# Spreading the source numbers of an edge list with TensorE products instead of broadcast loads

**Profile.** One profiled execution on the slowest core, in us unless ns is written; L12 is line 12 of the kernel. 1 busy time (PEld: TensorE's weight loads), 2 busy tenths in 40 slices (PEclk: granted clock), 3 DMA queues, 4 the chain that ended last, 5 costly groups with the idle time before them and its releaser, 6 DMA issues.

```text
span 8982.5 us, 280463 instructions
## 1 busy us (share of the span) xinstructions
PE 7086.5 (79%) x71517; PEld 5869.0 (65%) x71518; DVE 5794.7 (65%) x20464; ACT 3743.7 (42%) x11486; POOL 6053.4 (67%) x8200
## 2 busy tenths in 40 slices
PE   2788888888557777777778886888888888588887
PEld 2555555555446666666667886777767777577777
DVE  5777777777675555555555666578755688655887
ACT  5555555555342222222224556510045200356996
POOL 2777777777347777777774445777757777677773
PEclk5555555555565555555658898999999999799999
DMA  3455555543412222222225556965659755697555
GB/s 109 141 152 154 152 152 154 152 125 92 44 43 65 66 66 66 66 65 66 66 63 155 158 153 220 307 180 156 145 160 306 216 156 155 132 307 247 155 155 96
DMA packets 862015, 1261.27 MB, mean 140 GB/s; under 512 B 223555, under 2 KB 685597, under 8 KB 861823
## 3 DMA queue, kind: packets, MB, share of 16 engines
q1 hardware_dynamic: 553968, 697.48, 25.3%
q0 software_dynamic: 229664, 550.49, 24.4%
q10 hardware_dynamic: 78320, 12.56, 0.8%
HBM read 762.51 MB, written 497.41 MB: 140 GB/s over the span
## 4 chain that ended last, share of the span: by engine, by line
issue 29%; POOL 15%; PE 15%; DVE 13%; DMA 13%; SPq 7%; DVEq 6%; ACT 1%; POOLq 1%; ACTq 0%
PE banks L973 12%; POOL rows_dram L702 10%; DMA G<-table,idx_st 6%; SPq L551 5%; POOL G L617 4%; DMA units_dram<-MD 3%; DVE AGG L1801 2%; DVE S L1791 2%; DVE X L1801 2%; DVE AGG L1466 2%; DMA BIG<-units_dram,idx_u 2%; DVEq L1450 1%; DVEq L1801 1%; DVEq L1804 1%; SPq L546 1%
## 5 line engine op out<-in xcount | busy, mean ns | idle before, releaser
L702 POOL DMA_INDIRECT rows_dram<-H,idx_st x1664 | 1620.6, 974 | 516.3 <-issue 500.1
L617 POOL DMA_INDIRECT G<-table,idx_st x1664 | 1585.1, 953 | 544.9 <-issue 394.1
L626 POOL DMA_INDIRECT BIG<-units_dram,idx_u x1488 | 1490.7, 1002 | 477.1 <-issue 300.1
L973 PE MATMUL banks<-BIG,S 64*128 64x96 f32 x14880 | 1101.6, 292 | 236.1 <-DVE S L1791 198.2
L973 PEld LDWEIGHTS banks<-BIG,S 64*128 64x128 f32 x14880 | 962.7, 199 | 368.7 <-issue 330.9
L973 PE MATMUL banks<-BIG,CT 64*128 64x96 f32 x14880 | 1078.8, 287 | 107.0 <-DVE CT L1791 64.5
L973 PEld LDWEIGHTS banks<-BIG,CT 64*128 64x128 f32 x14880 | 944.5, 195 | 234.7 <-issue 192.4
L789 PE MATMUL banks<-WE,CT 32*128 32x192 f32 x3328 | 788.0, 595 | 382.8 <-DVE Z L1489 360.3
L1801 DVE TENSOR_TENSOR AGG<-AGG,banks 128x96 f32 x2976 | 749.8, 252 | 327.4 <-PE banks L973 70.3
L1279 ACT ACTIVATE MD<-banks 128x384 f32<-128x384 f32 x1488 | 727.1, 490 | 559.7 <-DMA units_dram<-MD 414.7
L789 PEld LDWEIGHTS banks<-WE,CT 32*128 32x128 f32 x3328 | 420.1, 306 | 697.6 <-DVE Z L1489 662.1
(11 more groups left out here) (310 smaller groups left out, 12423.6 us busy)
## 6 DMA issues: line engine op xcount, KB each, us to landing
units_dram<-MD SPq DMA_DIRECT2D x1488, 192.0 KB, 4.0
rows_dram<-blank SPq DMA_DIRECT2D x166, 600.0 KB
BIG<-rows_dram SPq DMA_DIRECT2D x248, 400.0 KB, 3.6
Z<-src_dram SPq DMA_DIRECT2D x279, 256.0 KB, 4.3
BIG<-dst_dram SPq DMA_DIRECT2D x416, 128.0 KB, 3.1
CT<-in_eaT SPq DMA_DIRECT2D x1664, 16.0 KB
G<-table,idx_st POOLq DMA_INDIRECT x1664
rows_dram<-H,idx_st POOLq DMA_INDIRECT x1664, 2.3
```

The source lines that it names most:

```text
L617: return pool.indirect_dma_start(out=G[:, u, 0:width], out_offset=None, in_=src_table, in_offset=bass.IndirectOffsetOnAxis(ap=idx_st[:, u: ...
L626: pool.indirect_dma_start(out=RD[:, r % DR_SLOTS, :], out_offset=None, in_=units_dram, in_offset=bass.IndirectOffsetOnAxis(ap=idx_u[:, par ...
L702: pool.indirect_dma_start(out=rows_dram, out_offset=bass.IndirectOffsetOnAxis(ap=idx_st[:, u:u + 1], axis=0), in_=MSG[:, u, :], in_offset= ...
L973: last = mm(banks_[h][:, 0:F], hot[own, u, :], rows[own, u * rows.shape[1] // UNIT:u * rows.shape[1] // UNIT + F], start=(u == 0), stop=(u ...
```

**Old kernel.**

- median of 3 runs: 9020.38 us (9011.71 to 9029.04)
- profiled execution, its own time: 8984.25 us
- its span: 8982.5 us
- TensorE matmuls busy: 7086.5 us, 79%
- VectorE busy: 5794.7 us, 65%
- ScalarE busy: 3743.7 us, 42%
- GpSimd busy: 6053.4 us, 67%
- mean granted TensorE clock: 0.737 of full speed
- granted clock from 3990 to 4010 us (ranking stage): 0.57
- VectorE's comparison of a group, 128 x 512: 0.48 us, median 0.478 to 0.489 by buffer
- stores of products: 1,488 of 192 KB
- list loads in the profile (spread over partitions): 256 KB each

**Reference program.**

```python
x = layernorm(x + L0(x, edge_index, edge_attr_32, ...))   # gated messages
x = layernorm(x + L1(x, edge_index, edge_weight))         # out[dst] += w * x[src]
x = layernorm(x + L2(x, edge_index, ...))                 # two GCN convolutions
x = layernorm(x + L3(x, edge_weight, src, dst, ...))      # out[dst] += w * x[src], then a linear map

def segment(X, src, dst, w):                              # the core of L1 to L3
    return jax.ops.segment_sum(w[:, None] * X[src], dst, num_segments=X.shape[0])
```

**Change tried.** The source numbers stay on the chip. After the list is written, it is read back once, as bytes, with one batch of four groups on each of 124 partitions, and ScalarE turns it into 16-bit numbers (`SRC_B`). In the expanding stages a TensorE product takes the place of each list load: column `batch` of the identity, repeated 128 times, times the 512 values of the group at hand in all batches, gives the group's 512 source numbers on all 128 partitions, in one of four PSUM banks. VectorE compares from PSUM (float32) instead of from bytes in SBUF. TensorE issues the product for the third group ahead before the matmuls of a group. The list loads of the expanding stages are gone, and SyncE has only the stores there. The semaphore `fold_mm` is merged into `head_pe`, whose counts have names now.

```diff
+        binf = bins[:, :, :].rearrange("p a b -> p (a b)")
+        SRC_B = binf[0:BATCHES, 0:4 * GROUP_ROWS].rearrange("p (k e) -> p k e", k=4)
+        SRC_U8 = binf[0:BATCHES, 4 * GROUP_ROWS:6 * GROUP_ROWS].bitcast(u8).rearrange("p (k e) -> p k e", k=4)
+        cast_bank = [PS[k] for k in (0, 1, 6, 7)]
...
-            def load_src(p, b, k):
-                sp.wait_ge(e_hot, b * 4 + (listed(p) + 4))
-                sp.nop(nofuse=True)
-                sp.dma_start(OHB[k], src_dram[ds(b * (4 * GROUP_ROWS), 4 * GROUP_ROWS)].partition_broadcast(P)).then_inc(s_row[k], 16)
-
             def store_units(p, i, r):
                 sp.wait_ge(e_ev, i * FR + (listed(p) + r + 5))
                 sp.nop(nofuse=True)
                 sp.dma_start(units_dram[ds(i * (FR * UNITS) + r * UNITS, UNITS), 0:UNIT * F], UR[:, r % UR_SLOTS, :]).then_inc(s_ur[r % UR_SLOTS], 16)
 
             def expand_io(p):
-                for b in range(3):
-                    load_src(p, b, b)
-                with sp.Fori(0, SROUNDS - 1) as i:
-                    for b in range(4):
-                        load_src(p, i * 4 + (b + 3), (b + 3) % 4)
-                        for r in range(4 * b, 4 * b + 4):
-                            store_units(p, i, r)
-                for b in range(4):
-                    if b == 0:
-                        load_src(p, SROUNDS * 4 - 1, 3)
-                    for r in range(4 * b, 4 * b + 4):
-                        store_units(p, SROUNDS - 1, r)
+                with sp.Fori(0, SROUNDS) as i:
+                    for r in range(FR):
+                        store_units(p, i, r)
 
             sp.wait_ge(s_norow, 16)
             sp.wait_ge(s_src, 16 * (SGROUPS // 4 + 1))
+            sp.dma_start(SRC_U8, src_dram.rearrange("(b k e) -> b k e", k=4, e=GROUP_ROWS)).then_inc(s_tb, 16)
             for p in (2, 3, 4):
                 sp.wait_ge(x_ready, p)
                 expand_io(p)
...
-                with pe.Fori(0, SROUNDS) as i:
+                def bytes_of(batch, r):
+                    mm(cast_bank[r % 4][:, 0:GROUP_ROWS], ident_b[0:BATCHES, ds(batch, 1)].to_broadcast([BATCHES, P]), SRC_B[:, r % 4, :],
+                       start=True, stop=True).then_inc(src_b, 1)
+
+                pe.wait_ge(x_ready, p)
+                pe.wait_ge(src_ev, SGROUPS // 4 + 5)
+                for r in range(3):
+                    bytes_of(0, r)
+                with pe.Fori(0, SROUNDS - 1) as i:
                     for r in range(FR):
+                        bytes_of(i * 4 + (r + 3) // 4, (r + 3) % FR)
                         group(i, r)
+                for r in range(FR):
+                    if r + 3 < FR:
+                        bytes_of((SROUNDS - 1) * 4 + (r + 3) // 4, r + 3)
+                    group(SROUNDS - 1, r)
...
+            act.wait_ge(s_tb, 48)
+            act_fn(SRC_B, SRC_U8, ACT.Copy).then_inc(src_ev, 1)
...
             def unit_pass(p, between=lambda: None):
                 def hot(i, r):
-                    dve.wait_ge(s_row[r // 4], i * 16 + 16 * (PAIRS // 2 + SROUNDS * (p - 2) + 1))
+                    dve.wait_ge(src_b, i * FR + (listed(p) + r + 1))
+                    row = cast_bank[r % 4][:, 0:GROUP_ROWS]
                     dve.wait_ge(e_mm, i * FR + (listed(p) + r + 1))
-                    v.tensor_scalar(HOT[r % 4].rearrange("p u e -> p (u e)"), OHB[r // 4][:, (r % 4) * GROUP_ROWS:(r % 4 + 1) * GROUP_ROWS],
-                                    part_f[:, 0:1], None, ALU.is_equal).then_inc(e_hot, 1)
+                    v.tensor_scalar(HOT[r % 4].rearrange("p u e -> p (u e)"), row, part_f[:, 0:1], None, ALU.is_equal).then_inc(e_hot, 1)
 
```

More of the change, by code:

```diff
@@ L33 @@
 HI_BINS, COUNTS, TILE_LIST, TILE_ROWS, ROWS_F, DST_BF = range(1, 7)
+PE_W2T, PE_COUNTS, PE_WU, PE_TILES = range(1, 5)
 SROUNDS = SGROUPS // FR
+BATCHES = SGROUPS // 4
 PAIR_GROUPS = 3
@@ L169, in build @@
         eps = sb("eps", [P, 1])
+        banks = ctx.enter_context(nc.psum_tensor("banks", [P, 8, 512], f32))
+        PS = [banks[:, i, :] for i in range(8)]
         Gf = G[:, :, :].rearrange("p a b -> p (a b)")
@@ L258, in build @@
         LOADS = 30
-        banks = ctx.enter_context(nc.psum_tensor("banks", [P, 8, 512], f32))
-        PS = [banks[:, i, :] for i in range(8)]
         seg_bank = [PS[0], PS[1]]
@@ L305, in build @@
         x_ev = sem("x_ev")
-        fold_mm = sem("fold_mm")
+        src_b = sem("src_b")
         fold_ev = sem("fold_ev")
@@ L764, in _ @@
             pe.wait_ge(t0_ev, NB // 2 + T0_SLOTS)
-            nc.tensor.transpose(PS[2][0:F, 0:F + 1], W2a[:, :], ident[0:F + 1, 0:F + 1]).then_inc(fold_mm, 1)
+            nc.tensor.transpose(PS[2][0:F, 0:F + 1], W2a[:, :], ident[0:F + 1, 0:F + 1]).then_inc(head_pe, 1)
             pe.wait_ge(head_ready, COUNTS)
@@ L771, in _ @@
             pe.wait_ge(fold_ev, 1)
-            mm(PS[3][0:F + 1, 0:F], W2T[:, :], U1g[:, :], start=True, stop=True).then_inc(fold_mm, 1)
+            mm(PS[3][0:F + 1, 0:F], W2T[:, :], U1g[:, :], start=True, stop=True).then_inc(head_pe, 1)
             pe.wait_ge(head_ready, TILE_LIST)
@@ L1380, in _ @@
             dve.engine_nop().then_inc(head_ready, 1)
-            dve.wait_ge(fold_mm, 1)
+            dve.wait_ge(head_pe, PE_W2T)
             v.tensor_copy(W2T[:, :], PS[2][0:F, 0:F + 1]).then_inc(fold_ev, 1)
@@ L1385, in _ @@
             step(v.memset(one, 1.0))
-            dve.wait_ge(head_pe, 1)
+            dve.wait_ge(head_pe, PE_COUNTS)
             step(v.tensor_copy(c, PS[6][:, 0:BINS]))
@@ L1407, in _ @@
             dve.engine_nop().then_inc(head_ready, 1)
-            dve.wait_ge(fold_mm, 2)
+            dve.wait_ge(head_pe, PE_WU)
             step(v.tensor_copy(WU[:, :], PS[3][0:F + 1, 0:F]))
-            dve.wait_ge(head_pe, 2)
+            dve.wait_ge(head_pe, PE_TILES)
             step(v.tensor_copy(tp_i[:, :], PS[7][0:2 * TCH, 0:P]))
```

**After the run.** The kernel now needs 4.7% more time.

The changed kernel takes 9447.86 us (median, 9422.65 to 9464.99) against 9017.66 us before: +430 us, a ratio of 1.0473, 95% interval 1.0451 to 1.0495. The forecast was slower too, but by only a fifth of that.

The account below looks back on a forecast made before the run. It took DMA transfers to bound the expanding stages before, TensorE after: 1,488 groups x (0.92 - 0.857) = +94 us, -10 us for earlier starts, a few us for the cast, about +85 us, so 9,105 us, range 9,025 to 9,215.

Parts of the forecast that it names:

- the direction: Whole kernel: slower by about +85 us; chances given were slower 0.76, the same 0.12, faster 0.12.
- the step of the prediction that failed: Each expanding-stage group on TensorE: 0.665 + 0.213 us, plus an estimated 0.04 us for form change, weight load and register arithmetic.
- What bounds the stage before: Expanding stages before the change: DMA transfers set the pace at 306 GB/s, 1,024 KB per batch, 0.857 us per group.
- Where the bound moves: Expanding stages without list loads: TensorE binds, at least 0.665 + 0.213 = 0.878 us per group.
- the comparison from PSUM: VectorE in the expanding stages: reading PSUM (0.49 us before) stays under the 0.92 us per group.
- The small terms: Start of each pass: some 3.5 us sooner without its first load, -10 us; casting the list adds a few us once.
- The base: Expanding stages before the change: 0.857 us per group, from 175 groups in 150 us.
- The rival: Expanding stages: product hides in gaps of group matmuls costing nearer 0.61 us; 0.83 us per group, kernel 8,975 us; faster 0.12.

**Why the direction was right and the size wrong.**

**The main cause.** The kernel became 430 us slower because each of the 1,488 groups in the three expanding stages (the stages that multiply one-hot matrices with the node table) got a product that uses all 128 output columns of the array, put between matmuls that use 64 each. TensorE then needs 0.665 us for the group, 0.213 us for the product's stream, and 0.25 us for going from the one form to the other and back, 1.13 us, where the transfers had set 0.85 us before. With the same product cut into two halves of 64 columns, the 0.25 us were gone: 0.88 us per group, stages of 435 us in place of 560, 9066.15 us in place of 9447.86. With the products issued in twos, so with half the borders, half of it was gone: 1.00 us per group, 9261.57 us. This is the step of the prediction that failed. It added up a group as 0.665 us for its matmuls, 0.213 us for the new product's stream, and 0.04 us for the change of form, the extra weight load and the register arithmetic together, with no row behind the last. That term measured 0.25 us, and with a fixed column in place of the one picked by a register it stayed there (stages of 559.5 to 561.5 us), so it is not the register arithmetic. The missing 0.21 us x 1,488 are 312 us, and the forecast of 9,105 us missed by 343. The direction did not hang on this term: with the product in halves, so without it, the kernel was still 48 us slower than before, a ratio of 1.0055. The Trainium skill, TensorEngine Tiling (Array Packing), section Tiling Modes, Key Properties, states that changing the tiling mode, not just the tile, drains the TensorE. The runs agree in that such a change costs time, 0.25 us for the way there and back at full clock. Whether it is a drain, or that the next weight load no longer runs beside the matmul before it (the group's loads began with its matmuls after the change, and 0.22 us ahead of them with the product in halves), no run separates.

**What bounds the stage before.** The prediction said that the transfers do, at 306 GB/s. The runs bear out that the list loads do: with the list loads taken away and nothing in their place, the stages fell from 421 to 333.5, 347.9 and 338.1 us and the kernel to 8776.72 us, against 9025.17. So the loads were worth some 245 us, and the change did cash that in. The waits agree: before, ScalarE's evictions waited 415 us in all for stores to land and VectorE's comparisons 458 us for list loads, and after the change neither waits for a transfer. No run separates the bytes of the loads from the time until they land; for the bytes speak the DMA engines' 92 to 95% and the landing of a store, 4.0 us before and 1.9 us after. The change paid for that with products that cost TensorE (560 - 340) x 3, some 660 us.

**Where the bound moves.** The prediction named TensorE as what sets the pace once the loads are gone, with 0.665 us for a group alone and 0.213 us for the product. Both terms were right: with the product in halves the parts of a group stand 0.66 and 0.22 us apart, and the sum 0.878 us is the measured 0.88. The granted clock stayed at 1.00 in the windows inside the stages, so the clock is no part of the loss.

**VectorE.** The prediction said that the comparison from PSUM would stay below the period, without a number. It went from 0.48 to 0.75 us. That is indeed below the period, and it had no effect on the time: with the comparison back in SBUF and the products kept, the stages took 560.3 to 561.4 us, the same. With the product in halves VectorE would be next, busy 128 of 150 us.

**The small terms.** For the passes' earlier start, less the cast of the list, about -10 us plus a few was forecast. The earlier start shows at 6 of its 10 us: from the start of the last operation ahead of a pass to the first group matmul it is 3.8, 4.1 and 9.6 us before and 2.1, 1.9 and 7.3 us after. The cast gives it back: ScalarE waited 6.4 us for the bytes and cast them in 1.9 us ahead of the norm, which began 8 us after the last list store in place of 2.6, so some 6 us once. The stages explain 417.5 of the 430 us, and the 12 that remain are less than the runs of one kernel differ by (9422.65 to 9464.99 us). The base was a little off as well: 0.857 us per group from a window where the queues are full, 0.850 over whole stages, worth 10 us.

**The rival** in the prediction, that the product hides in gaps of the group's matmuls at 0.83 us per group, was wrong: the parts add up even with the product in halves (0.88 us), and there are no gaps.

**What to carry to other kernels.**

When an engine is to take over work from a full queue, add up its own pace without the queue, the new stream, and the borders between old and new matmuls. Look at the shapes of the rows: in this kernel 128*64 beside 124*128 meant a change of form that cost 0.25 us there and back, more than the 512 columns themselves (0.213 us). Give the new product the column form of its neighbours, or gather several between two borders. A releaser named in a wait is only the last one to signal: a run with that engine made faster tells whether it was the cause.

**What the runs showed of the hardware.**

- Going from half-width to full-width products costs TensorE 0.15 us and going back 0.10 us, at full clock. Going from float32 to 16 bits within one form costs nothing that can be seen (0.66 and 0.22 us between the starts).
- The cost is nearly the same time at the lower clock. The first groups of the first expanding stage ran at a granted clock of 0.50. The first view is after the change, the second (two groups in a row of 32 records) before it:

```profile
5475.55 0.61 PE L1004 MATMUL banks<-bins,ident_b 124*128 124x512 bf16 x1
5476.09 1.55 PE L1000 MATMUL banks<-G,S 128*64 128x96 f32 x16
5477.57 0.61 PE L1004 MATMUL banks<-bins,ident_b 124*128 124x512 bf16 x1
```

```profile
5450.41 2.83 PE L1006 MATMUL banks<-G,S 128*64 128x96 f32 x32 [52.65 <-DVE S L1849]
5453.03 1.75 PE L1006 MATMUL banks<-G,CT 128*64 128x96 f32 x32
```

One period is 2.02 us. A group alone takes 2.62 / 2 = 1.31 us there, and the product's stream about 0.43 us, twice that at full clock. So some 0.28 us are left for the two borders, against 0.25 us at full clock, while the streams doubled.

- VectorE's comparison of 128 x 512 takes 0.75 us with float32 in PSUM as its source, and with bytes in SBUF 0.48 us before the change and mostly 0.57 us with the products kept. The Trainium skill, VectorE: DVE Perf Modes, section Why PSUM operands drop a tier, says that a PSUM operand holds float32 at the basic rate. The durations agree in direction, but as both the place and the type changed, no run here tells the one from the other.
- The run with the product in halves used a fixed column and so the numbers of the wrong batch. A form that picks the batch and stays in half width was not tried.
